# Moving the adj unit within a cycle of the first pass

### What is the reference?

```python
h = relu(layernorm(x))
S = (h @ W_l) @ (h @ W_r).T
B = softmax(S, axis=-1) @ h
x = x + adj @ h + gamma * (B @ W_h @ W_g)
h = relu(layernorm(x))
scale = sum(d_list * filt * d_list, axis=0)
x = x + adj @ (scale[:, None] * (adj @ (h @ weight))) + bias
```

### Which lines change?

In a cycle, the first of its units is issued between the scores and the products with the probabilities. A second unit, where a cycle has one, stays behind the transposes. The other engines' lists are unchanged.

```diff
@@ -1122,6 +1122,8 @@
                 c, at = n // 16 - 1, n % 16
                 if n < ONE:
                     score_unit(n)
+                for u in first_units(n)[:1]:
+                    unit(u)
                 if 0 <= n - PV_LAG < ONE:
                     prob_use(n - PV_LAG)
                 if 0 <= n - TR_LAG < ONE:
@@ -1130,7 +1132,7 @@
                     pe.wait_ge(acc_out, turn_cycle[n] + 1)
                     wait(pe, rows_ok, turn_cycle[n])
                     turn_rows(0)
-                for u in first_units(n):
+                for u in first_units(n)[1:]:
                     unit(u)
                 if n >= ONE:
                     for y in second_units(n):
```

### Where does the old version spend its time?

The page is one execution under the profiler, slowest core; times in us unless marked ns, Lnnn a source line. Parts: engine busy times, 40 slices in busy tenths (PEclk is TensorE's granted clock), DMA queues, the critical chain, the costliest instruction groups (busy, mean ns, idle before and its releaser), DMA issues.

```text
span 1060.7 us, 14720 instructions
## 1 busy us (share of the span) xinstructions
PE 1043.5 (98%) x5232; PEld 871.3 (82%) x5232; DVE 831.1 (78%) x1271; ACT 715.5 (67%) x1018; POOL 346.3 (33%) x164
## 2 busy tenths in 40 slices
PE   7999999999999999999999999999999999999998
PEld 6788888888888887888888888887888888888886
DVE  6877788787788787778778788779885666599886
ACT  5866676666667667667667667767884555577774
POOL 1864545545546446446445554100000000000000
PEclk8999999999999999999999999999999999999999
DMA  9588888888878887987988988888996776699991
GB/s 201 148 218 217 216 216 222 242 218 236 236 210 236 230 216 213 246 215 213 249 212 225 250 213 310 289 360 350 392 362 259 279 274 232 228 365 397 398 384 42
DMA packets 120729, 270.95 MB, mean 255 GB/s; under 512 B 8016, under 2 KB 94800, under 8 KB 113232
## 3 DMA queue, kind: packets, MB, share of 16 engines
q1 hardware_dynamic: 120080, 269.74, 82.8%
q10 hardware_dynamic: 576, 0.26, 0.1%
HBM read 195.00 MB, written 74.97 MB: 255 GB/s over the span
## 4 chain that ended last, share of the span: by engine, by line
PE 93%; DVE 3%; ACT 2%; issue 1%; DMA 0%; SPq 0%; DVEq 0%; ACTq 0%
PE bank L990 16%; PE bank L1002 10%; PE bank L1017 6%; PE bank L1100 5%; PE bank L1098 5%; PE bank L1099 5%; PE bank L1019 5%; PE bank L1018 5%; PE bank L1037 5%; PE bank L1035 5%; PE bank L1036 5%; PE bank L1093 5%; PE bank L1095 5%; PE bank L1094 5%; PE bank L1043 1%
## 5 line engine op out<-in xcount | busy, mean ns | idle before, releaser
L388 POOL TENSOR_TENSOR asplit<-turned,asplit 128x1024 fp32r<-128x1024 f32 x128 | 306.6, 2395 | 301.0 <-ACT asplit L790 300.9
L799 ACT ACTIVATE probT<-bank 128x512 fp32r<-128x512 f32 x256 | 138.9, 594 | 183.3 <-PE bank L1002 183.1
L538 DVE TENSOR_SCALAR_CACHE_REDUCE slots<-bank 128x1024 f32<-128x1024 f32 x128 | 156.3, 1221 | 96.1 <-PE bank L990 95.9
L990 PE MATMUL bank<-keys,qsplit 128*128 128x512 f32 x768 | 200.9, 398 | 4.1 <-DVE keys L496 2.0
L570 DVE TENSOR_TENSOR probT<-bank,probT 128x512 fp32r<-128x512 f32 x256 | 163.2, 678 | 30.3 <-ACT probT L799 29.5
L990 PEld LDWEIGHTS bank<-keys,qsplit 128*128 128x128 f32 x768 | 144.6, 191 | 36.2 <-DVE keys L496 2.5
L564 DVE STREAM_TRANSPOSE turned<-adj_raw 128x1024 f32<-128x1024 f32 x128 | 159.0, 1242 | 2.1 <-DMA adjT<-turned 1.5
L790 ACT ACTIVATE asplit<-turned 128x1024 fp32r<-128x1024 f32 x128 | 135.3, 1057 | 30.4 <-PE bank L1037 29.7
L808 ACT ACTIVATE slots<-slots,small 128x1024 f32<-128x1024 f32 x128 | 147.5, 1152 | 3.7 <-DVE small L546 2.7
L1002 PEld LDWEIGHTS bank<-ident,slots 128*128 128x128 f32 x1024 | 120.1, 141 | 17.7 <-ACT slots L808 1.0
L1002 PE MATMUL bank<-ident,slots 128*128 128x128 f32 x1024 | 133.4, 273 | 0.3 <-ACT slots L808 0.3
(11 more groups left out here) (160 smaller groups left out, 1760.4 us busy)
## 6 DMA issues: line engine op xcount, KB each, us to landing
adj_raw<-in_adj_dram SPq DMA_DIRECT2D x128, 512.0 KB, 8.6
adjT<-turned SPq DMA_DIRECT2D x128, 512.0 KB, 5.6
slots<-adjT SPq DMA_DIRECT2D x32, 2048.0 KB, 9.7
adj_raw<-adjT SPq DMA_DIRECT2D x24, 2048.0 KB, 9.6
h_dram<-h_new SPq DMA_DIRECT2D x14, 256.0 KB, 9.1
xb<-in_x_dram SPq DMA_DIRECT2D x32, 64.0 KB, 7.0
x_dram<-xb SPq DMA_DIRECT2D x8, 256.0 KB, 6.8
keys<-h_dram SPq DMA_DIRECT2D x2, 1024.0 KB, 11.5
```

Source lines behind the costliest of these rows:

```text
L388: nc.gpsimd.tensor_tensor(a_lo[n % 2], turned[n % NT], a_hi[n % 2].bitcast(f32), ALU.subtract)\
L538: nc.vector.tensor_scalar(slot[slot_of[b][j][i]], scores_of(n)[:, :], -1.0, None, ALU.mult, ALU.min, accum_out=pmin[:, b // 2 % 2, j, i:i ...
L990: last = mm(sco_ps[:, 512 * f:512 * (f + 1)], a, k[:, col:col + 512], start=s, stop=e)
```

### How fast was the old version?

| | |
|---|---|
| time, median of 3 | 1060.62 us |
| profiled execution | 1062.46 us, span 1060.7 us |
| TensorE matmul busy | 1043.5 us, 98% |
| VectorE busy | 831.1 us, 78% |
| ScalarE busy | 715.5 us, 67% |
| GpSimd busy | 346.3 us, 33% |
| share of TensorE in the chain that ended last | 93% |
| adj units, L1035 to L1037 | 256 matmuls each; 110.5, 99.9 and 100.6 us |
| GpSimd low part of adj, L388 | 128 instructions, 2395 ns each |
| ScalarE high part of adj, L790 | 128 instructions, 1057 ns each |

### Did it help?

New time over old: 1.0158, so slower.

The change makes the kernel slower: 1078.24 us in the median of four runs (1077.0 to 1079.21) against 1060.53 us before, a ratio of 1.0158 with a 95% interval of 1.0141 to 1.0175. The profiled execution took 1077.31 us with a span of 1075.5 us, 14.8 us more than the span before.

The account below looks back on a forecast made before the run. The prediction took TensorE as the limit, busy 199.11 of 200 us in the first pass. Stalls of about 16 us, less 1.5 us of removed waits, led to a forecast of 1075 us, range 1065 to 1084.

Parts of the forecast that it names:

- Only waits can change: On TensorE in the first pass: its work stays the same, so at most some 2 us of idle time can be gained.
- Ordinary cycles: Cycles without block boundary, second unit or table load: low part ends 5.6 us after the transposes, wanted at 6.4; no stall.
- Blocks' ends: At six of seven block boundaries the unit waits for ScalarE to free the accumulator: 1.1 us each, 6.6 us.
- The eight second units: In eight two-unit cycles the second unit comes 1.4 us sooner after the transposes, before its low part: 0.8 us each, 6.4 us.
- The table loads: Around the square root, once per block, loads push ScalarE's chain back 1.3 us; less slack 0.4 us seven times, 2.8 us.
- Old waits on the probabilities' low part: Waits on the probabilities' low half vanish because VectorE evicts the scores earlier: 1.5 us gained.
- The way to a gain: ScalarE and GpSimd chain moves forward with earlier scores, no new wait, old waits vanish: 1058.8 us; faster by over 0.2% 0.07.

### Why was the prediction right, and where its terms were off?

**The main cause.** TensorE, busy 98% before, now waits in front of the adj unit, because the unit now comes sooner behind the transposes of the cycle before while ScalarE's list, which feeds it, still follows those transposes. Between cycles 20 and 127 this costs 14.1 us. With TensorE's order kept as changed and ScalarE's accumulator copy and next high part put ahead of its exponential, these cycles took 563.6 us against 563.9 before and 578.0 with the change alone, and the kernel 1062.87 us against 1078.24 with the change alone. With the accumulator copy alone put ahead it took 1070.56 us, with the high part alone 1068.69 us: about half the loss is the wait for the accumulator at the blocks' ends, half the wait for GpSimd's low part, which is made from ScalarE's high part.

**Only waits can change, some 2 us to gain.** This held. The matmuls are the same 5232. Their busy time rises from 1043.5 to 1047.0 us, but that is how the waits are recorded: at cycle 22 the gap between two cycles grew by 0.67 us and the recorded wait is 0.28 us, at cycle 38 it is 1.44 and 1.07 us, and the rest of each wait counts as busy.

**Ordinary cycles hold.** This held: counted by the start of each cycle's scores in the two traces, the gap from one to the next stays at 4.97 to 5.01 us (4.88 right behind a stall). All growth sits in 18 of the 107 cycles, and the sizes below are how much their gaps grew.

**Blocks' ends: 1.1 us at six of seven, 6.6 us.** The forecast was a stall of the block's first unit until ScalarE has copied the accumulator. The mechanism and the count were right, the size was short: 1.44, 1.35, 0.77, 1.39, 1.41 and 1.79 us, 8.2 us, of which 7.3 us came back with the accumulator taken early. The rows that the forecast used give 1.0 us (434.82 less 433.82), which I wrote as 1.1. Two things were missing from each. I took 1.54 us for the scores from their first start to their modelled end, but a matmul's record lasts 0.39 us and the next one starts 0.23 us behind its start (439.81 and 440.04 in the changed kernel), so the unit is due some 0.2 us earlier. And the unit starts 0.14 us after the copy ends (444.52 to 444.66). The largest, 1.79 us, is where ScalarE also copies the attention's accumulator (0.61 us) in that cycle. The boundary without a stall, before block 1, has its last unit as the second unit of a cycle, still behind the transposes. That it is this which spares it is read from the trace and from another kernel: with the unit moved in the first unit's cycle alone, and the last unit left behind the transposes, the six others cost 0.8 us in all; with both moved, 8 us.

**The eight second units, 6.4 us.** The forecast was 0.8 us each, because the second unit now comes 1.4 us sooner behind the transposes. Right in kind, too large: five of them cost 0.67 to 0.77 us and a sixth 1.45 us, 4.9 us in all. The two others (cycles 36 and 106) cost about 0.1 us and nothing; the cycle before them has four and eight more matmuls on TensorE behind its transposes (its gap before is 5.35 and 5.79 us and not 4.99), which gives ScalarE and GpSimd that much more time. That reading is from the two traces and no run isolates it. The 1.45 us are the one where the table loads fall in; TensorE waits 1.47 us there. The forecast named this one at nearer 1.7 us, though its rows give 1.3 us (411.64 less 411.70 - 1.4), and its sum has it at 0.8.

**The table loads, 2.8 us.** The forecast was 0.4 us at each of the seven places where ScalarE loads tables around the square root: a load of 1.3 us less the slack of an ordinary cycle. Five of seven cost 0.63 to 0.66 us, 3.2 us, the sixth is in the 1.45 us above, and at the seventh, in cycle 127, TensorE waits 0.35 us; the loads take 1.28 us each, and the one before the exponential pushes the high part back. On what such a load costs, the Trainium skill (ScalarE: Activation LUTs, What ACT_TABLE_LOAD costs) gives about 1283 ns for the load, with which the trace agrees (1283 ns, all of them), and about 1380 ns more for a drain. The measurement decides here: the exponential starts within 0.02 us of the end of the load (241.75 + 1.28 = 243.03, started 243.05), and the load within 0.02 us of the end of the last copy, so there is no such time in this chain.

**Old waits on the probabilities' low part that go, 1.5 us.** Three went, 1.7 us in all. The longest one, in the last score cycle, did not: it grew from 0.89 to 1.62 us. The evictions did come sooner: VectorE's wait for the scores fell from 95.9 to 27.6 us.

**The sum.** Some 14.5 us was forecast from the cycles, 14.1 us was measured in them. That the two are so close is in part luck: two terms too small (8.2 and 3.2 us measured for 6.6 and 2.8) and one too large (4.9 for 6.4) cancel, one more of 0.5 us was not forecast (in cycle 65, where GpSimd makes the low part of the new h, 1.30 us, between two low parts of adj), and after most waits the next gap is 0.1 us shorter. The median moved by 17.7 us, and the profiled executions by 14.85 us (1062.46 to 1077.31). Of these 14.85 us, 0.1 lie before cycle 20 and 0.6 behind cycle 127. The other 3 us or so of the median are in executions without a trace; that they too come from the start is inferred from their mean granted clocks. The kernel before took 1059.0 to 1060.5 us in executions with a mean granted clock of 1.000, and 1063.3 to 1063.6 us at 0.993; the changed kernel's eight executions had 0.994 to 0.996. At 0.995 both are on record: 1061.4 to 1062.5 us before, 1078.15 us after. Whether the change makes the lower clock likelier is open: kernels with ScalarE's list altered or only six cycles moved had 0.993 in some executions and 0.999 in others.

**The way to a gain.** I gave some chance to a chain of ScalarE and GpSimd that moves forward with the scores. It does not, as its list waits for the transposes; VectorE's part did.

### What carries over to other kernels?

When a unit of work is moved within the cycle of a saturated engine, compare its new start with the end of each thing that feeds it, measured from the event that the feeding engine waits for, and look at the odd cycles (a block's end, a doubled unit, a table load): the ordinary one can have slack and all the cost sit in some 20 of 120. Move the feeding engines' lists along with it; here one copy and one activation put ahead of an exponential gave back all 14.1 us between cycles 20 and 127, though only 0.25 us over the kernel before, since there was nothing to gain on an engine 98% busy. And a test that makes the change in one cycle alone has to take the neighbour cycle into account, whose order sets how much time the feeder has: here the six block ends cost 0.8 us with one cycle moved and 8 us with both.

### What did the runs show of the hardware?

A tiny VectorE operation can take as long as a large one of GpSimd. The product at L585 (128 x 4, both inputs in SBUF) took 0.27 us in the mean before and 1.11 us after, with nothing changed in it; L577 went from 0.60 to 1.28 us. In the changed kernel's timeline:

```profile
441.48 1.10 DVE L585 TENSOR_TENSOR small<-small 128x4 f32<-128x4 f32 x1
```

It starts inside GpSimd's low part of adj (L388), which ran from 440.18 to 442.57, and ends 0.02 us behind it. In the thirteen other cases where GpSimd was running when L585 or L577 started, they end about 0.02 us behind GpSimd's instruction as well, for instance at 181.25 for 181.23 and 610.40 for 610.38. In the kernel before, thirteen of the sixteen do the same, but most start when GpSimd's instruction is nearly over. VectorE's low parts of the probabilities (PSUM and SBUF inputs) ran in the same stretches at nearly their usual length (689 ns on average, against 683 outside). The Trainium skill (SBUF — State Buffer, Who interferes with whom) says that a VectorE instruction with two SBUF inputs contends with a GpSimd instruction that reads SBUF, over a port pair that is an exclusive lock, and that the order of issue decides who blocks; the trace agrees. The blocked time is booked as busy and is no work: the two lines make 12.2 of the 27.2 us by which VectorE's busy time rose. Between cycles 20 and 126 of the changed kernel TensorE does not wait for the low parts of the probabilities that stand behind these products on VectorE. In the kernel before, one such block reached TensorE:

```profile
341.88 2.42 POOL L388 TENSOR_TENSOR asplit<-turned,asplit 128x1024 fp32r<-128x1024 f32 x1 [1.12 <-ACT asplit L790]
...
342.52 1.79 DVE L577 TENSOR_TENSOR small<-small 128x4 f32<-128x4 f32 x1
...
344.31 1.27 DVE L570 TENSOR_TENSOR probT<-bank,probT 128x512 fp32r<-128x512 f32 x2
...
345.04 0.50 PE L1017 MATMUL bank<-probT,stat_hi 128*128 128x512 f32 x1
```

The low part of the probabilities (L570) had to stand behind the blocked product, and TensorE's next product behind the low part; this is the old delay of 0.3 us that the change removed.

The first 60 us have a granted clock of their own. In the stretch from 20 to 60 us it was 0.88 in the profiled execution of the kernel before and of the changed one, 0.83 to 0.87 in those of five further kernels, and 1.00 in that of the kernel with the unit moved in twelve cycles only; the engine's two levels are 2.4 and 1.2 GHz, so these are means over both. Cycle 20 started at 101.1 and 101.3 us, at 102.2 to 103.3 us, and at 98.6 us. Before and within that stretch TensorE had idle time (busy 6.2 of 10 us from 10 to 20 us in the kernel before); from 60 to 100 us, where it is busy 40.00 of 40 us, every execution shows 1.00. The execution that stayed at 1.00 had as much idle time before (busy 14.50 of the first 20 us, against 14.63), so the traces do not show what made the difference. The order does not decide it: two kernels whose order is that of before up to cycle 36 started cycle 20 at 98.6 and at 103.1 us. These 4.5 us are more than several of the effects measured here.
